# Both attentions rebuilt: scores in fp32 by head pairs in row groups, the causal mask added by TensorE

### Which function is being tuned?

```python
# layer 0
scores = jnp.einsum('bhqd,bhkd->bhqk', q, k) / hd ** 0.5
causal = jnp.tril(jnp.ones((S, S), dtype=bool))
scores = jnp.where(causal, scores, -jnp.inf)
attn = jax.nn.softmax(scores, axis=-1)
o = jnp.einsum('bhqk,bhkd->bhqd', attn, v).transpose(0, 2, 1, 3).reshape(B, S, D)
a = o @ Wo + bo + x
...
# layer 1
scores = jnp.einsum('bhnd,bhnod->bhno', q, K_all) * scale
scores = scores + pos_bias.T[None, :, None, :]
scores = jnp.where(valid[None, None], scores, -jnp.inf)
alpha = jax.nn.softmax(scores, axis=-1)
out = jnp.einsum('bhno,bhnod->bhnd', alpha, V_all)
```

### Which lines change?

- The stacks, their parts, the DMA copies that fill them and the rows of the maxima are gone. Queries and keys stay in fp32.
- The weights of the projections of queries and keys are laid out with one head in every 32 columns (8 used, the rest zero; `wqp`, `wkp`). So each projection (`qk` step) leaves a group of four heads at partitions 0, 32, 64 and 96: 16 such pairs of projections instead of 3.
- A score matmul reads 8 partitions (9 with the row of the maximum) and is fp32. The two heads of a pair stand in different row groups of TensorE and write to different PSUM banks. Each `max` and `unit` step takes two banks.
- In layer 0 the mask is put into PSUM by a bf16 matmul of the identity with a mask tile, ahead of the scores that add to it. It is so in both passes. VectorE then takes the maxima of two heads with one plain reduction. GpSimd zeroes nothing.
- The maxima are written where a transpose brings them to the ninth row of each head, and VectorE subtracts the transposed tile from the queries' tile.
- ScalarE moves the keys out of PSUM with their bias, VectorE the queries. The exponential of layer 0 works on two banks at once, with up to 384 or 512 columns in each; in layer 1 a unit has all the key blocks of a head pair.
- The common order of steps is replaced by a written list for each engine. Nearly all steps move in it; in the list of TensorE the first `mm1` steps stand between the attention of the first and the second half of the queries.

The diff, cut to its core (`...` marks what is left out):

```diff
-        stackQ = sb("stackQ", [P, H, T], BF16)
-        stackK = sb("stackK", [P, H, T], BF16)
+        sQ = (sb("sQ0", [P, G, T]), sb("sQ1", [P, G, HALVES * P]))
+        sK = (sb("sK0", [P, G, T]), sb("sK1", [P, G, T]))
+        maxP = sb("maxP", [P, G, HT, P])
         vAug = sb("vAug", [P, HALVES, NT, H, VW])
...
+                def queries_and_keys(l, a, g):
+                    kT = keys_in(l, a)
+                    pe.wait_ge(pads_ready[l], 3 if l == 0 else 2)
+                    ring_wait(pe, ("qk", l, a, g))
+                    bank, nq = ring_bank(("qk", l, a, g)), P * ntiles(l)
+                    nc.tensor.matmul(ps[:, bank, 0:HW], wkp[:, P * g:P * (g + 1)], kT, start=True, stop=True,
+                                     skip_group_check=True)
                     if l == 1:
                         pe.wait_ge(own_ready, a + 1)
-                    ring_wait(pe, ("q", l, a))
-                    nc.tensor.matmul(ps[:, ring_bank(("q", l, a)), 0:nq], wq[l], qT, start=True, stop=True)\
-                        .then_inc(q_ps[l], 1)
+                    nc.tensor.matmul(ps[:, bank + 1, 0:nq], wqp[:, P * g:P * (g + 1)],
+                                     ownT[:, tile(a)] if l else kT, start=True, stop=True,
+                                     skip_group_check=True).then_inc(qk_ps[l], 1)
...
+                    if l == 0:
+                        if f == 0:
+                            pe.wait_ge(pool_const, POOL_CONSTANTS)
+                        for b in (bank, bank + 1):
+                            if a == 0:
+                                o = ps[:, b, :].rearrange("p (c t) -> p c t", t=P)[:, 0:3:2, :]
+                                nc.tensor.matmul(o, ident_bf[:], mask_q[:].unsqueeze(1).to_broadcast([P, HT, P]),
+                                                 start=True, stop=False, skip_group_check=True)
+                            else:
+                                n = keys_of(0, tiles_[0][0])
+                                nc.tensor.matmul(ps[:, b, n - P:n], ident_bf[:], mask_q[:], start=True, stop=False,
+                                                 skip_group_check=True)
+                    for i, c in tiles_:
+                        n = keys_of(l, i)
+                        for j in (0, 1):
+                            r = rows_of(2 * p + j, HD)
+                            ins = nc.tensor.matmul(ps[:, bank + j, c:c + n], sQ[l][r, g, tile(i)],
+                                                   sK[l][r, g, T - n:T] if l else sK[l][r, g, 0:n], start=l == 1,
+                                                   stop=True, skip_group_check=True)
+                    ins.then_inc(s1_ps[l], 1)
...
+                def turn_maxima(l, a, g):
+                    pe.wait_ge(max_done[l], fills_for(l, a, g))
+                    small_bank("turn", l, a, g)
+                    turn_tiles(SMALL_BANK, [maxP[:, g, i, :] for i in range(ntiles(l))], small_ps)
+                def unit_scores(l, u):
+                    a, g, part, p = units[l][u]
+                    pe.wait_ge(small_free, small("turn", l, a, g))
+                    ring_wait(pe, ("unit", l, u))
+                    bank, q = ring_bank(("unit", l, u)), queries(l, a)
+                    masked = l == 0 and part == a
+                    if masked:
+                        for b in (bank, bank + 1):
+                            o = ps[:, b, :].rearrange("p (c t) -> p c t", t=P)[:, 0:3:2, :]
+                            nc.tensor.matmul(o, ident_bf[:], mask_k[:].unsqueeze(1).to_broadcast([P, HT, P]),
+                                             start=True, stop=False, skip_group_check=True)
+                    for kt, c, w in blocks(l, a, part):
+                        for j in (0, 1):
+                            r = rows_of(2 * p + j, HD + 1)
...
+                def keys(l, a, g):
+                    act.wait_ge(small_free, small("bvec"))
+                    act.wait_ge(qk_ps[l], G * a + g + 1)
+                    ks = half(1 - a) if l else half(a)
+                    nc.scalar.activation(sK[l][:, g, ks], ps[:, ring_bank(("qk", l, a, g)), 0:HW], ACT.Identity,
+                                         bias=bvec[:, g, 2 * l + 1:2 * l + 2], scale=1.0).then_inc(k_ready[l], 1)
...
+                def queries_scaled(l, a, g):
+                    dve.wait_ge(qk_ps[l], G * a + g + 1)
+                    nq = P * ntiles(l)
+                    nc.vector.tensor_scalar(sQ[l][:, g, queries(l, a)], ps[:, ring_bank(("qk", l, a, g)) + 1, 0:nq],
+                                            SCALE, bvec[:, g, 2 * l:2 * l + 1], ALU.mult, ALU.add)\
+                        .then_inc(q_ready[l], 1)
+                def values(l, a):
...
                 def row_max(l, f):
-                    if l == 0 and f == 0:
-                        dve.wait_ge(pool_const, POOL_CONSTANTS)
+                    a, g, p, tiles_ = fills[l][f]
                     if l == 1 and f == 0:
                         dve.wait_ge(bias_loaded, 16 * G)
+                    maxP_free(l, a, g)
                     dve.wait_ge(s1_ps[l], f + 1)
...
+                    bank = ring_bank(("max", l, f))
+                    for i, c in tiles_:
                         n = keys_of(l, i)
-                        o = ps[:, ring_bank(("max", l, f)), c:c + n]
-                        extra = mask_q[:, T - n:T] if l == 0 else bias_kT[:, h, 0:n]
-                        t = turns.index(((i // HT if l == 0 else i), h // TH * TH))
-                        m = (t * ntiles(l) + (i % HT if l == 0 else 0)) * TH + h % TH
-                        ins = nc.vector.tensor_tensor_reduce(out=o, in0=o, in1=extra, scale=1.0, scalar=LOWEST,
-                                                             op0=ALU.add, op1=ALU.max,
-                                                             accum_out=maxq[:, l, m:m + 1])
+                        if l == 0:
+                            ins = nc.vector.tensor_reduce(maxP[:, g, i % HT, max_columns(p)], ps[:, bank:bank + 2, c:c + n],
+                                                          AX.X, ALU.max)
+                        else:
+                            for j in (0, 1):
+                                o, m = ps[:, bank + j, 0:n], 32 * (2 * p + j) + HD
+                                ins = nc.vector.tensor_tensor_reduce(
+                                    out=o, in0=o, in1=bias_kT[:, 4 * g + 2 * p + j, 0:n], scale=1.0, scalar=LOWEST,
+                                    op0=ALU.add, op1=ALU.max, accum_out=maxP[:, g, 0, m:m + 1])
                     ins.then_inc(max_done[l], 1)
...
+                def minus_maxima(l, a, g):
+                    q = sQ[l][:, g, queries(l, a)]
+                    dve.wait_ge(small_ps, small("turn", l, a, g))
+                    nc.vector.tensor_tensor(q, q, ps[:, SMALL_BANK, 0:P * ntiles(l)], ALU.subtract)\
+                        .then_inc(small_free, 1)
...
```

And of what is removed, the copies into the stack, and the mask on GpSimd:

```diff
-                def stack_parts(l, a):
-                    qpart, kpart = pieces[l][2:]
-                    done = stack_ready[0][l + a]
-                    qs, ks = queries(l, a) if l else slice(0, T), half(1 - a) if l else slice(0, T)
-                    if (l, a) == (1, 0):
-                        sync.wait_ge(k_parts[1], 1)
-                        for row in (KR, KR + 1):
-                            sync.dma_start(stackK1[row:row + 1, :, :], ones_bf[:]).then_inc(done, 16)
-                    for i in range(PARTS):
-                        sync.wait_ge(q_parts[l], PARTS * a + i + 1)
-                        for j in range(i * PARTS, (i + 1) * PARTS):
-                            sync.dma_start(sQ[l][HD * j:HD * (j + 1), :, qs], qpart[i]).then_inc(done, 16)
-                    sync.wait_ge(k_parts[l], PARTS * (a + 1))
-                    for j in range(PARTS - 1, PAIRS, PARTS):
-                        sync.dma_start(sK[l][HD * j:HD * (j + 1), :, ks], kpart[PARTS - 1]).then_inc(done, 16)
                 def load_rest():
                     sync.dma_start(rest[:], d["rest"]).then_inc(rest_loaded, 16)
@@ -652,23 +513,12 @@
                         skew = bass.AP(tensor=scr.tensor, offset=4 * g * LBW, ap=[[1, P], [LBW, 4], [1, T]])
                         sync.dma_start(bias_kT[:, heads, :], skew).then_inc(bias_loaded, 16)
...
-                def stack_parts(l, a):
-                    kpart = pieces[l][3]
-                    ks = half(1 - a) if l else slice(0, T)
-                    for b in range(PARTS - 1):
-                        pool.wait_ge(k_parts[l], PARTS * a + b + 1)
-                        for j in range(b, PAIRS, PARTS):
-                            nc.gpsimd.dma_start(sK[l][HD * j:HD * (j + 1), :, ks], kpart[b])\
-                                .then_inc(stack_ready[1][l + a], 16)
-                def causal(l, u):
-                    if l == 0 and diagonal(u):
-                        a, g, kt, j, nh = units[0][u]
-                        o = probs[0][a][kt][:, j:j + nh, 0:P]
```

(148 more changed lines are left out.)

683 lines of the change are left out of this document (236 added, 447 removed).

### Where does the old version spend its time?

The page is one execution under the profiler, slowest core; times in us unless marked ns, Lnnn a source line. Parts: engine busy times, 40 slices in busy tenths (PEclk is TensorE's granted clock), DMA queues, the critical chain, the costliest instruction groups (busy, mean ns, idle before and its releaser), DMA issues.

```text
span 309.7 us, 4389 instructions; the slowest of 8 cores (307.9 to 309.7 us)
## 1 busy us (share of the span) xinstructions
PE 221.3 (71%) x1490; PEld 149.7 (48%) x1490; DVE 182.0 (59%) x552; ACT 125.4 (40%) x222; POOL 57.1 (18%) x85
## 2 busy tenths in 40 slices
PE   0462000338897895889698999999886696899894
PEld 0230000213332452247444689879774296797663
DVE  3475000399987739973656465256496754576783
ACT  1201400024333532455964566565443356027460
POOL 2644000003544230310132321004000040000000
PEclk9995555555555555555957999999999579799999
DMA  6019655107350330000000396004796035000000
GB/s 114 0 29 77 65 56 62 18 1 204 97 180 3 89 112 0 0 0 3 0 1 0 57 270 224 3 0 66 89 301 207 5 53 64 2 3 0 12 0 11
DMA packets 15080, 19.18 MB, mean 62 GB/s; under 512 B 4722, under 2 KB 7994, under 8 KB 15058
## 3 DMA queue, kind: packets, MB, share of 16 engines
q1 hardware_dynamic: 14002, 17.32, 25.3%
q0 software_dynamic: 1056, 1.58, 4.6%
HBM read 14.47 MB, written 0.17 MB: 47 GB/s over the span
## 4 chain that ended last, share of the span: by engine, by line
PE 38%; DVE 24%; DMA 13%; SPq 10%; issue 6%; ACT 5%; POOL 3%; DVEq 0%; ACTq 0%; POOLq 0%
PE ps L887 9%; DMA stackK<-probs_all 7%; SPq L621 6%; PE ps L794 6%; DVE ps L1275 6%; PE ps L854 5%; PE ps L771 4%; DMA ssm<-ssm 4%; PE ps L748 3%; SPq L624 3%; DVE ssm L1375 3%; PE ps L858 2%; DVE probs_all L1301 2%; DVE ssm L1367 2%; DVE ssm L1379 2%
## 5 line engine op out<-in xcount | busy, mean ns | idle before, releaser
L887 PE MATMUL ps<-w2s,mid 128*128 128x128 f32 x384 | 60.2, 289 | 0.0
L887 PEld LDWEIGHTS ps<-w2s,mid 128*128 128x128 f32 x384 | 54.4, 200 | 6.2 <-issue 4.0
L1275 DVE CUSTOM_DVE_ANT_0 ps<-ps,mask_q 128x384 f32<-128x384 f32 (+2 forms) x64 | 30.1, 514 | 36.3 <-PE ps L748 36.0
L748 PE MATMUL ps<-stackK,stackQ 72*128 72x384 bf16 (+2 forms) x64 | 24.2, 470 | 33.5 <-DMA stackK<-probs_all 28.6
L854 PE MATMUL ps<-h2T,w1s 128*128 128x256 f32 x128 | 39.2, 421 | 0.2 <-DVE maxq L1275 0.2
L1015 ACT ACTIVATE mid<-ps,rest 128x256 f32<-128x256 f32 x64 | 28.5, 475 | 25.2 <-PE ps L854 25.1
L1153 POOL TENSOR_TENSOR ssm<-ssm 128x512 f32<-128x512 f32 x16 | 20.3, 1266 | 97.5 <-DVE ssm L1379 97.5
L794 PE MATMUL ps<-probs_all,vAug 128*16 128x128 f32 (+1 forms) x384 | 30.0, 403 | 6.4 <-ACT o_sb L986 3.2
L973 ACT ACTIVATE probs_all<-ps 128x512 f32<-128x512 f32 x40 | 23.1, 595 | 24.5 <-PE ps L771 24.1
L748 PEld LDWEIGHTS ps<-stackK,stackQ 72*128 72x128 bf16 x64 | 7.6, 134 | 43.6 <-DMA stackK<-probs_all 30.2
L1046 ACT ACTIVATE ssm<-ssm,negA 128x512 f32<-128x512 f32 x16 | 11.3, 719 | 42.5 <-DVE ssm L1354 29.8
(11 more groups left out here) (200 smaller groups left out, 319.3 us busy)
## 6 DMA issues: line engine op xcount, KB each, us to landing
w1s<-in_w SPq DMA_DIRECT2D x16, 256.0 KB, 5.4
w2s<-in_w SPq DMA_DIRECT2D x16, 256.0 KB, 5.8
bias_kT<-scr SPq DMA_DIRECT2D x4, 1024.0 KB, 12.4
stackQ<-probs_all SPq DMA_DIRECT2D x9, 128.0 KB
stackK<-probs_all POOLq DMA_DIRECT2D x6, 128.0 KB, 10.9
ssm<-ssm POOLq DMA_DIRECT2D x12, 64.0 KB, 4.6
stackQ<-ssm SPq DMA_DIRECT2D x18, 32.0 KB
rest<-in_rest SPq DMA_DIRECT2D x1, 472.0 KB
```

Source lines behind the costliest of these rows:

```text
L748: ins = nc.tensor.matmul(ps[:, ring_bank(("max", l, f)), c:c + n], sQ[l][0:KR, h, tile(i)], sK[l][0:KR, h, T - n:T] if l else sK[l][0:KR, ...
L887: ins = nc.tensor.matmul(ps[:, out_bank(l, a, e), tile(i)], mid[:, m + P * i:m + P * (i + 1)], w2s[:, e, ft, :], start=(ft == 0 and i == 0 ...
L1275: ins = nc.vector.tensor_tensor_reduce(out=o, in0=o, in1=extra, scale=1.0, scalar=LOWEST, op0=ALU.add, op1=ALU.max, accum_out=maxq[:, l, m ...
```

### How fast was the old version?

| quantity | before |
|---|---|
| time, median of 3 runs | 315.04 us (313.05 to 315.32) |
| the profiled execution | 311.57 us |
| its span on the slowest core | 309.7 us |
| span of the eight cores | 307.9 to 309.7 us |
| mean granted TensorE clock of the cores | 0.763 to 0.778 |
| PE busy | 221.3 us (71%), 1490 matmul records |
| VectorE (DVE) busy | 182.0 us (59%) |
| ScalarE (ACT) busy | 125.4 us (40%) |
| GpSimd (POOL) busy | 57.1 us (18%) |

### What happened to the run time?

Slower: a run takes 6.5% more time than it did.

The changed kernel takes 334.71 us (median of 4 runs, 334.34 to 335.34) against 314.05 us (median of 4 runs, 312.85 to 315.32) of the kernel before: a ratio of 1.0655, 95% interval 1.0598 to 1.0712. It is slower by 6.6%.

A forecast was written before the change was run, and what follows sets the result against it. It took the wait for the stacks' DMA copies as the first bound, then TensorE, at half clock in the first attention. 315 - 40 (earlier start) + 30 (TensorE work) - 13 (other waits) = 292 us, range 272 to 312 us.

The forecast's parts named there:

- the copies' wait goes, and the start moves by 40 us: Start of the kernel: without the stacks' DMA copies the first scores can start near 18 us, 40 us gained.
- the other waits: Waits within the attentions, VectorE's lighter maxima and the maxima's small DMAs: 13 us less.
- a pair in two row groups costs about one head: Score matmuls: a head pair in row groups costs as much as one head, taken from four heads' products in column groups.
- I expect about half of it at full clock: TensorE in layer 0, expert products moved in between: about half at full clock, some 30 us more work.
- the forecast's 30 us: TensorE's added work with about half of it at full clock: some 30 us.
- only 10 us more to do: TensorE's added work if all of it ran at full clock: about 10 us.
- the price at half clock: TensorE's added work if layer 0 stayed at half clock: 55 to 60 us.
- The rival that was named: Clock stays at 0.50 through layer 0's attention, 58 us more TensorE work, near 320 us; slower by over 1%: chance 0.15.
- The scores of layer 0: 8 pairs x 2,560 columns on TensorE: 34 us at full clock, 69 us at half; before, 24.2 and 21.8 us.
- Layer 1: TensorE's added work in layer 1: about 4 us.
- The projections and transposes: More projections and transposes on TensorE: 10 to 18 us added.
- The masks: Some 16,000 bf16 columns added on TensorE: 14 to 17 us at half clock, 7 to 8 at full.

### Why was the prediction wrong?

The forecast was 292 us, from a range of 272 to 312 us, and faster with a chance of 0.78. The measured time is 334.71 us.

**The main cause.** The changed kernel is slower because TensorE, which now sets its time, does most of layer 0's attention at 1.2 GHz, and what keeps the clock down there is that the fp32 score products read only 8 or 9 rows of their row groups. From the first to the last score of layer 0 the clock was 0.61, and this stretch took 153 us. With 32 rows read, the added ones zero, the same work took 107 us at a clock of 0.94 (in an execution of 283.36 us), and the kernel took 291.77 us in the median of six executions, 7% less than the kernel before instead of 6.6% more.

**Right: the copies' wait goes, and the start moves by 40 us.** The prediction had the scores start as soon as the projections were out of PSUM, with no copies to wait for. The first score matmul started at 17.1 us instead of 58.4 us, as forecast (near 18 us).

**Too small: the other waits.** The waits within the attentions, for VectorE's maxima and for the maxima's small DMAs, were put at 13 us. TensorE's idle time fell by 65.2 us in all, so by some 25 us besides the 40 us. This error was to the good.

**Right: a pair in two row groups costs about one head.** It was read off the column groups of the value products. A pair's step of 384 columns per head took 1.58 us at half clock. With both heads put in one row group the step took 2.85 us and the kernel 433.37 us.

**The step that failed: "I expect about half of it at full clock".** The reasoning was that the expert products moved in between would lift the clock through layer 0, so that TensorE would have some 30 us more to do. It had 88.1 us more. The clock did rise where the expert products ran, to 0.94 from 110 to 120 us, but it fell back to 0.57 and then 0.50 in the score steps behind them: over 18 to 160 us it was 0.57, and it rose for good only at the end of the attention. The profile before already showed the danger: from 100 to 130 us TensorE was 79% busy at a clock of 0.50, with score stacks of 72 rows. With 32 rows read, TensorE was busy for 255.4 us (in the profile of an execution of 283.36 us), so 54 of the 88.1 us hang on the clock and 34 us are left.

That these 34 us and the 291.77 us with 32 rows read lie next to the forecast's 30 us and 292 us is chance. The forecast was for half of the work at full clock, and with all of it at full clock it had only 10 us more to do, where 34 us were measured at a clock of 0.96 in layer 0 and 0.85 in layer 1.

**Mis-sized as well: the price at half clock.** The rival that was named, slower near 320 us if the clock stayed down, is what happened, but it was sized at 58 us more work where 88.1 us were measured. The scores of layer 0 were to add 23 us (69 us at half clock, less 46 us before) and added 32 us. Layer 1 was put at 4 us more, and its scores alone grew by 16.8 us. The projections and transposes were put at 10 to 18 us and cost 27 us (28.3 against 6.7 us, 8.2 against 2.7 us), since each group of four heads needs its own products of 128 columns of mostly zero weights. The masks were put at 14 to 17 us of half clock and took 19.9 us; without them the kernel took 318.01 us, 16.7 us less. Each pair's step takes some 0.3 us above its columns (1.58 us against 1.29 us), which the sum did not have; what causes the 0.3 us was not tried.

**Not the cause:** the new order of steps. With the same order and layouts, and queries and keys kept in bf16 so that each score product is one pass, the kernel took 275.57 us.

On the clock the Trainium skill says (TensorE: Matmul & The Clock Gate, Part 1) that the slow clock is the default and that activity releases it. The traces agree on the direction: in the kernel before the clock was 0.50 from 40 to 50 us, where TensorE did nothing, and in the changed kernel it rose to 0.94 under the expert products. But from 18 to 160 us TensorE's records covered 98% of the time and the clock was still 0.57: being busy in the profile was not enough, and reading more rows in the same products changed it.

### What carries over to other kernels?

A TensorE that is 98% busy in the profile can still run at half its clock: read the granted clock of the very stretch before pricing what is moved onto it, and price it at that clock until a row shows the clock rising under that kind of product. When a product uses a few rows of a row group, try letting it read the whole group with zeros in the rest. Here the step took the same 1.58 us at half clock, and the kernel gained 43 us by the clock. It was tried for fp32 products alone, and it does not promise the full clock: some cores still fell to 0.50 for a stretch. And taking a wait away gives only what the next limit leaves: 65 us of idle time went, 88 us of work came.

### What did the runs show of the hardware?

- The granted clock depends on more than whether TensorE is busy: with the same columns and order, 8 or 9 rows read gave 0.61 from the first to the last score of layer 0 (18 to 171 us), 32 rows gave 0.94 (18 to 125 us).
- The rows read are not the only thing: with 32 rows the clock was 0.50 from 112 to 120 us on one core that was busy throughout, and in the kernel before it was 0.50 from 80 to 90 us with 72 and 74 rows in the scores and TensorE busy for 9.27 of 10 us. What decides it was not found.
- The clock rose to 0.94 from 110 to 120 us of the changed kernel, where expert products that read 128 rows ran; in the attention behind them it was 0.50 again from 130 to 150 us.
- It follows within one kernel: with 32 rows in layer 0 alone the clock was 0.88 to 0.96 there and 0.59 to 0.67 over the eight cores in the scores of layer 1; with 32 rows there too, seven cores had 0.90 to 0.97 and one 0.72.
- An fp32 matmul that reads 32 rows takes no longer than one that reads 9: 1.58 us for the pair's step in both cases at half clock.
- Two row groups with fp32 products run side by side: 1.58 us for a pair against 2.85 us in one row group.
